# A two-stage graph network: order of the key transposes, the edge sums and the bank clearing in layer 0

### What is the reference?

```python
h = relu(layernorm(x))
# layer 0
scores = sum(Q[dst] * type_matmul(K[src], W_edge, edge_type), -1) / sqrt(128) * mu[edge_type]
attn = exp(scores - segment_max(scores, dst)[dst]) / (segment_sum(...)[dst] + 1e-10)
x = x + segment_sum(V[src] * attn[:, None], dst)
# layer 1, edge part: needs nothing of layer 0
tw = tanh(relu(layernorm(edge_time[:, None] @ ta_w1 + ta_b1)) @ ta_w2 + ta_b2)
a_edge = (tw @ g_ew * g_att_edge).sum(-1)            # 4 heads, 2 convolutions: 8 rows
loop_a_edge = segment_sum(a_edge, dst) / max(deg, 1) # edge value of each node's own loop
# layer 1, node part
h = relu(layernorm(x)); h = layernorm(relu(h @ ip_w1 + b)) @ ip_w2 + b; ...
x = x + gat_conv(gat_conv(h, a_edge, loop_a_edge), a_edge, loop_a_edge)
```

### What does the change do?

- First walk: the keys of the next group are transposed before the edge terms instead of after them, and no longer across the border of a super; in the last super each group's keys are transposed at its own start. The last two supers are waited for by quarters.
- Softmax: the score transposes stand before the last edge terms, and the load of x stands ahead of the first walk's loop. ScalarE clears the accumulator and makes the negated scores.
- Edge sums: no scan stands inside the carry steps; two stand before the second walk, five in its loop and one behind it. The softmax sum has a carry of its own. The border tiles (`over`) are made after the loop. The corrections and the reordering copy of the edge rows stand behind the norm; their store and gathers follow.

```diff
-        raw9 = node[0:Q, 0:H3 * ROW].rearrange("p (h c) -> p h c", c=ROW)
-        sum9 = node[0:Q, H3 * ROW:2 * H3 * ROW].rearrange("p (h c) -> p h c", c=ROW)
+        SX, SM, SZ = (node[0:Q, i * ROW:(i + 1) * ROW].unsqueeze(1) for i in (7, 8, 9))
+        sums = node[0:Q, 10 * ROW:18 * ROW].rearrange("p (h c) -> p h c", c=ROW)
...
+        unit = cut(8 * SUP * P, NW).rearrange("p (b f) -> p b f", f=P)
+        by_edge = ring[0:Q, 8 * SUP * P + NW:8 * SUP * P + NW + H2 * ROW]
...
+
+        def ahead(gg, last):
+
+            return (gg + 1) % GPS != 0 and not (last and gg >= GPS)
 
...
-                if last and h == 1:
+                if last:
                     for q in range(GPS):
-                        sp.wait_ge(S(f"late{q}"), 64)
+                        sp.wait_ge(S(f"late{q}" if h else f"row{q}"), 64)
...
+            sp.wait_ge(S("zero_out"), 32)
+            load_x()
...
-                sp.dma_start(raw9[lo:hi, 0:H2, :], aedge_d.rearrange("h (q c) -> q h c", c=ROW)[lo:hi, :, :]).then_inc(S("ae_in"), 16)
+                sp.dma_start(sums[lo:hi, :, :], aedge_d.rearrange("h (q c) -> q h c", c=ROW)[lo:hi, :, :]).then_inc(S("ae_in"), 16)
...
             sp.wait_ge(S("mae1"), 1)
-            sp.dma_start(ends_d.rearrange("(q c) h -> q (c h)", c=ROW),
-                         raw9[:, 0:H2, :].rearrange("p h c -> p (h c)")).then_inc(S("ends_out"), 16)
-            sp.dma_start(den_d.rearrange("(q c) a -> q (c a)", c=ROW), sum9[:, H2, :]).then_inc(S("ends_out"), 16)
+            sp.dma_start(den_d.rearrange("(q c) a -> q (c a)", c=ROW), SZ[:, 0, :]).then_inc(S("ends_out"), 16)
...
-            sp.wait_ge(S("ends_out"), 32)
-            load_x()
             sp.wait_ge(S("x1"), 1)
             sp.dma_start(x1_d, nodes[0].rearrange("p b f -> p (b f)")).then_inc(S("x1_out"), 16)
+            sp.wait_ge(S("mae1"), 2)
+            sp.dma_start(ends_d.rearrange("(q c) h -> q (c h)", c=ROW), by_edge).then_inc(S("ends_out"), 16)
...
-                                                S(f"late{j // TPR}" if last and h == 1 else f"got{h}"), 16)
+                                                S((f"late{j // TPR}" if h else f"row{j // TPR}") if last else f"got{h}"), 16)
...
-            pool.wait_ge(S("ends_out"), 32)
+            pool.wait_ge(S("ends_out"), 16)
...
                                         bass.IndirectOffsetOnAxis(ap=endi[0:n, b:b + 1], axis=0)).then_inc(S("sums_in"), 16)
+            pool.wait_ge(S("ends_out"), 32)
             for b in range(NB):
...
+                    if gg == 0 or not ahead(gg - 1, last):
+                        take_keys(g, gg, first)
                     act.wait_ge(S("m1"), g + 1)
                     if not f:
                         act.wait_ge(S("m2"), g - 1)
                     act.activation(hid[gg % 2], bank(4), ACT.Relu, bias=tacol[:, 0:1]).then_inc(S("relu"), 1)
-                    if not (last and gg == 2 * GPS - 1):
+                    if ahead(gg, last):
                         take_keys(g + 1, gg + 1, first)
                     act.wait_ge(S("m2"), g + 1)
...
+            act.wait_ge(S("score"), Q)
+            act.wait_ge(S("ae"), Q)
+
+            def clear(banks):
+                for i in banks:
+                    n = min(512, NWP - i * 512)
+                    a = act.activation(bank(i)[:, 0:n], zero[:, 0:n], ACT.Copy)
+                a.then_inc(S("cleared"), 1)
+
+            clear(range(1, 7))
             act.wait_ge(S("xm"), 1)
-            act.activation(raw9[:, H2, :], raw9[:, H2, :], ACT.Exp).then_inc(S("exp"), 1)
-
-
+            act.activation(SX[:, 0, :], SX[:, 0, :], ACT.Exp).then_inc(S("exp"), 1)
+            act.wait_ge(S("sm0"), 1)
+            clear([0])
+            act.activation(nsc[:, :], sc[:, :], ACT.Copy, scale=-1.0).then_inc(S("nsc"), 1)
             act.wait_ge(S("nsc"), 1)
...
-            def carried(k, n, tile, back):
+            def carry_ends(k, n, tile, back):
 
                 pe.wait_ge(S("local"), k + 1)
                 pe.transpose(bank(7)[0:n, 0:Q], tile[:, :, 0 if back else ROW - 1], ident[0:Q, 0:Q]).then_inc(S("carT"), 1)
+
+            def carry_back(k, n, back):
                 pe.wait_ge(S("carS"), k + 1)
                 pe.transpose(bank(7)[0:Q, P:P + n], carry[0:n, 1:Q + 1] if back else carry[0:n, 0:Q],
                              ident[0:n, 0:n]).then_inc(S("carB"), 1)
+
+            def carried(k, n, tile, back):
+                carry_ends(k, n, tile, back)
+                carry_back(k, n, back)
 
...
-                if last and h == 1:
-                    pe.wait_ge(S(f"late{gg - GPS}"), 64)
+                if last:
+                    pe.wait_ge(S(f"late{gg - GPS}" if h else f"row{gg}"), 64)
...
+                    if gg == 0 or not ahead(gg - 1, last):
+                        turn_keys(i, gg, first, last)
                     if gg % 2 == 0:
 
                         _, w = nc.values_load_multi_w_load_instructions(
                     if not (first and gg < 1):
                         pe.wait_ge(S("relu"), g)
                     pe.matmul(bank(4), lhs16[:, :], rateb[h][:, gg % GPS * ROW:(gg % GPS + 1) * ROW], start=True, stop=True).then_inc(S("m1"), 1)
+                    if ahead(gg, last):
+                        turn_keys(i, gg + 1, first, last)
                     if not (first and gg < 1):
                         if not (first and gg < 2):
                             pe.wait_ge(S("ae"), g - 1)
                         edge_terms(g - 1, gg + 1)
-                    if gg < 2 * GPS - 1:
-                        turn_keys(i, gg + 1, first, last)
-                    elif not last:
-                        turn_keys(i + 1, 0, False, False)
                     pe.wait_ge(S("kT_sb"), g + 1)
                     if not (first and gg < 2):
                         pe.wait_ge(S("score"), g - 1)
             pe.wait_ge(S("qtpad"), 1)
...
-            pe.wait_ge(S("ae"), Q - 1)
-            edge_terms(Q - 1, 1)
-
-
             pe.wait_ge(S("score"), Q)
+            pe.wait_ge(S("kT_sb"), Q)
             for k in range(TPR):
                 t = pe.transpose(bank(0)[0:Q, k * P:(k + 1) * P], sc[:, k:T:TPR], ident[:, :])
             t.then_inc(S("scT"), 1)
-            carried(0, 1, sum9[:, H2 - 1:H2, :], False)
-            carried(1, 1, sum9[:, H2:H3, :], True)
+            pe.wait_ge(S("ae"), Q - 1)
+            edge_terms(Q - 1, 1)
+            carried(0, 1, SM, False)
+            carried(1, 1, SZ, True)
             pe.wait_ge(S("exp"), 1)
             for k in range(TPR):
-                t = pe.transpose(bank(0)[:, k * Q:(k + 1) * Q], raw9[:, H2, k * P:(k + 1) * P], ident[0:Q, 0:Q])
+                t = pe.transpose(bank(0)[:, k * Q:(k + 1) * Q], SX[:, 0, k * P:(k + 1) * P], ident[0:Q, 0:Q])
             t.then_inc(S("wb"), 1)
 
             def blocks(t):
 
 
             pe.wait_ge(S("b0"), 1)
-            pe.wait_ge(S("cleared"), 1)
+            pe.wait_ge(S("cleared"), 2)
 
             def walk2(s, k, round_):
                 pe.wait_ge(S(f"v_in{k}"), 16 * round_)
...
-                    carried(2, H3, sum9, False)
+                    carried(2, 1, SZ, False)
...
+            carry_ends(3, H2, sums, False)
             pe.wait_ge(S("over"), 1)
             pe.wait_ge(S("v_over"), 16 * (NB - 1))
             for b in range(NB - 1):
                 mm = pe.matmul(acc[:, (b + 1) * P:(b + 2) * P], over[:, b, :], kv_over[:, b, P:KV], start=False, stop=True, skip_group_check=True)
             mm.then_inc(S("sum"), 1)
-
-
-            turn(1, NG, lambda b: nodes[1][:, b, :])
+            carry_back(3, H2, False)
+
+
...
-            def carry_over(n, tile, masks, row_masks, start, ops, back, meanwhile=()):
+            def carry_run(n, row_masks, start, ops, back):
 
                 k = carries[0]
                 carries[0] += 1
                 end = Q if back else 0
                 c.did(v.memset(carry[0:n, end:end + 1], start))
-                next(meanwhile, None) if meanwhile else None
                 v.wait_ge(S("carT"), k + 1)
                 run, came = carry[0:n, 1 - back:Q + 1 - back], bank(7)[0:n, 0:Q]
                 if back:
                     v.tensor_tensor_scan(run[:, ::-1], row_masks[:, ::-1], came[:, ::-1], start, *ops).then_inc(S("carS"), 1)
                 else:
                     v.tensor_tensor_scan(run, row_masks, came, start, *ops).then_inc(S("carS"), 1)
-                next(meanwhile, None) if meanwhile else None
-                v.wait_ge(S("carB"), k + 1)
+
+            def carry_fix(n, tile, masks, ops):
+
+                v.wait_ge(S("carB"), carries[0])
                 for h in range(n):
                     c.did(v.scalar_tensor_tensor(tile[:, h, :], masks, bank(7)[0:Q, P + h:P + h + 1], tile[:, h, :], *ops))
                 c.wait()
+
+            def carry_over(n, tile, masks, row_masks, start, ops, back):
+                carry_run(n, row_masks, start, ops, back)
+                carry_fix(n, tile, masks, ops)
...
```

(124 more changed lines are left out.)

### Where does the old version spend its time?

How to read it: one execution, slowest core, us unless ns; L and a number is a source line. 1 busy time by engine, 2 the same in 40 slices (tenths; PEclk the granted TensorE clock), 3 DMA queues, 4 the chain that set the end, 5 groups by cost and what they waited for, 6 DMA issues and landing times.

```text
span 2176.8 us, 33743 instructions
## 1 busy us (share of the span) xinstructions
PE 1449.8 (67%) x9664; PEld 1102.0 (51%) x9665; DVE 1402.4 (64%) x3915; ACT 674.7 (31%) x1007; POOL 1423.0 (65%) x1501
## 2 busy tenths in 40 slices
PE   5977877878775596756641687855666505888554
PEld 2643433434342495555640677754555405777553
DVE  5835333433335896769988777745689877777457
ACT  2323333333332462457740000000577601000004
POOL 1356777777775370077777777777677777777772
PEclk9999999999998798866555899977556557999875
DMA  4986555555556574045552422221255525222211
GB/s 119 369 292 170 153 162 152 166 167 150 167 169 193 170 246 136 1 131 142 141 136 62 140 53 53 54 52 29 92 144 139 146 67 166 54 53 54 53 41 31
DMA packets 155816, 273.10 MB, mean 125 GB/s; under 512 B 31497, under 2 KB 99874, under 8 KB 147135
## 3 DMA queue, kind: packets, MB, share of 16 engines
q1 hardware_dynamic: 100658, 153.38, 22.2%
q0 software_dynamic: 53344, 114.46, 20.0%
q10 hardware_dynamic: 1722, 4.07, 0.8%
HBM read 194.33 MB, written 77.45 MB: 125 GB/s over the span
## 4 chain that ended last, share of the span: by engine, by line
PE 31%; DVE 18%; POOL 17%; DMA 14%; issue 10%; ACT 8%; SPq 1%; DVEq 0%; POOLq 0%; ACTq 0%
PE ps L1024 12%; POOL ring L557 10%; DMA src<-lo_d 8%; POOL ring L627 6%; DVE ring L1894 4%; PE ps L1039 4%; ACT oh L801 3%; ACT oh L803 3%; PE ps L980 2%; DVE node L1229 2%; DVE wk L1905 2%; DMA ring<-kv_table,idx 2%; PE ps L940 2%; PE ps L911 2%; PE ps L951 2%
## 5 line engine op out<-in xcount | busy, mean ns | idle before, releaser
L627 POOL DMA_INDIRECT ring<-row_table,idx x832 | 809.7, 973 | 253.6 <-issue 247.5
L1024 PE MATMUL ps<-ring,wk 128*128 128x128 f32 x3328 | 449.7, 291 | 175.6 <-DVE wk L1905 164.4
L1024 PEld LDWEIGHTS ps<-ring,wk 128*128 128x128 f32 x3328 | 411.2, 200 | 213.9 <-issue 212.9
L557 POOL DMA_INDIRECT ring<-kv_table,idx x416 | 394.0, 947 | 128.9 <-issue 124.8
L1905 DVE TENSOR_SCALAR wk<-iota,relbT 128x256 f32<-128x256 f32 x832 | 275.6, 378 | 153.7 <-PE ps L1024 152.6
L1140 PE MATMUL ps<-A,oh 128*128 128x100 bf16 x2496 | 204.2, 268 | 126.4 <-ACT oh L803 124.0
L1140 PEld LDWEIGHTS ps<-A,oh 128*128 128x128 bf16 x2496 | 183.8, 132 | 146.5 <-issue 115.5
L1663 DVE SCALAR_TENSOR_TENSOR ps<-iota,relT,ps 128x128 f32<-128x128 f32 x416 | 121.0, 353 | 137.0 <-PE ps L980 137.0
L1827 DVE TENSOR_REDUCE weights<-wk 128x800 f32 (+1 forms) x104 | 163.9, 1576 | 0.1
L1654 DVE COPY ring<-ps 8x512 f32<-8x512 f32 x103 | 69.9, 679 | 145.3 <-PE ps L940 145.3
L831 ACT ACTIVATE ps<-weights 128x512 f32<-128x512 f32 (+1 forms) x8 | 4.1, 516 | 505.3 <-DVE ring L1894 505.3
(11 more groups left out here) (317 smaller groups left out, 2144.9 us busy)
## 6 DMA issues: line engine op xcount, KB each, us to landing
v_spill<-ring SPq DMA_DIRECT2D x26, 1024.0 KB, 5.7
ring<-v_spill SPq DMA_DIRECT2D x26, 1024.0 KB, 5.0
src<-lo_d SPq DMA_DIRECT2D x104, 256.0 KB
kv_table<-ring SPq DMA_DIRECT2D x16, 1024.0 KB, 4.5
ring<-row_table,idx POOLq DMA_INDIRECT x832, 2.5
kv_table<-node SPq DMA_DIRECT2D x8, 1024.0 KB, 5.6
ring<-kv_table,idx POOLq DMA_INDIRECT x440, 4.3
starts_d<-node SPq DMA_DIRECT2D x2, 1664.0 KB
```

What stands on the lines that cost most here:

```text
L557: pool.indirect_dma_start(kv_buf[h][:, j, :], None, kv_table, bass.IndirectOffsetOnAxis(ap=idx[:, h * SUP + j:h * SUP + j + 1], axis=0)).t ...
L627: pool.indirect_dma_start(rows[:, s, j, :], None, row_table[l], bass.IndirectOffsetOnAxis(ap=idx[:, s * SUP + j:s * SUP + j + 1], axis=0)) ...
L1024: mm = pe.matmul(acc[:, ds(block * P + half * P, P)], onehot[:, half * P:(half + 1) * P], row, start=False, stop=True, skip_group_check=True)
```

### What were the times without the change?

| | before |
|---|---|
| time, median of 3 | 2179.68 us |
| profiled execution, its time / its span | 2178.87 us / 2176.8 us |
| mean granted clock of TensorE | 0.816 |
| PE busy | 1449.8 us (67%) |
| DVE (VectorE) busy | 1402.4 us (64%) |
| ACT (ScalarE) busy | 674.7 us (31%) |
| POOL (GpSimd) busy | 1423.0 us (65%) |
| gathers of the first walk (L557), 416 of them | 394.0 us busy, 128.9 us idle before them, 124.8 of that "issue" |
| first and last of these gathers start at | 130.3 us / 662.3 us |

### Faster or slower?

Faster: a run takes 1.1% less time than it did.

The changed kernel takes 2157.07 us (median of 4 runs, 2156.35 to 2157.41) against 2179.88 us before (4 runs): a ratio of 0.9885, 95% interval 0.987 to 0.9899, or 22.8 us less. The profiled execution took 2156.35 us, with a span of 2154.3 us.

The account below looks back on a forecast made before the run. The prediction took GpSimd's 416 gathers to bound the first walk, and summed gains and cost over the kernel: 5 + 10 + 20 - 8.5 = 26.5 us less, 2153 us, range 2141 to 2167.

Parts of the forecast that it names:

- Second walk: 20 us forecast: Second walk: 20 of TensorE's 31.6 us idle, mostly waits for VectorE's late one-hots, go; five scans fit VectorE's slack.
- the 4 us charged to the border tiles: End of the second walk: border tiles, now behind the last one-hots, cost some 4 us.
- the strongest way to a slower kernel: Second walk, unbroken: TensorE's clock drops for half of 104.1 us, adding about 52 us, near 2205 us; slower given 0.04.
- Softmax: 10 us forecast: Before the second walk: the maximum no longer waits for edge rows and ScalarE clears; 10 us gained.
- First walk: 5 us forecast: First walk's tail: edge terms come earlier for the edge-row load, and the last four groups lose small gaps; 5 us gained.
- only its tail counts: First walk, bound by GpSimd: moved transposes shorten TensorE's round, not the walk; gain only after the last gather.
- Behind the norm: 8.5 us of cost forecast: Behind the norm: 5.5 us for VectorE's corrections and copy plus 3 us for the gathers into ncol.
- 5.5 us were put on the path: Behind the norm: eight corrections and the copy hold VectorE 9.3 us, 5.5 on the path, as TensorE works meanwhile.
- 3 us were given to the gathers into `ncol`: Behind the norm: the 25 gathers end about when their values are needed, costing 3 us more.

### Why was the prediction right, and where a step missed?

**The main cause.** The forecast was 2153 us, and 2157.07 us was measured; the direction and most of the size came out. The kernel became faster mainly because VectorE's edge work no longer stands between the one-hot tiles that TensorE waits for in the second walk. From the walk's first product to the first node update it took 132.7 us before and 109.2 us after, 23.5 us less. With the border tiles, the edge scans and the corrections put back into its first six supers, and no transfer moved, the stretch took 125.8 us; with the border tiles alone put back, 116.7 us. A rival by which the moved transfers had done it would have left both at 109. So of the 23.5 us, 16.6 came back with VectorE's work (1.2 of these in the first 96 products, ahead of the first pause), and 6.9 did not: the kernel before also made a reordering copy of 3.9 us there and showed 8.2 us of issue between its border tiles, where the runs with them put back showed 0.8, and neither of the two was tried.

**Second walk: 20 us forecast, 23.5 measured.** The forecast was that 20 of TensorE's 31.6 us of idle time go. The idle time was misread: 9.2 of the 31.6 us stood ahead of the walk's first product and belong to the softmax. Inside the walk it fell from 22.4 us to 2.8, which is 19.6 us, so that the 20 came out is in part luck: the 4 us charged to the border tiles behind the loop were not there either, as they were done at 798.4 us, and the walk's last product started at 801.4. The term that was missing is the products themselves. They took 100.1 us instead of 104.1, and the mean granted clock over the walk was 0.99 (698 to 808 us) instead of 0.92 (713 to 841 us in the kernel before). A drop of the clock was named as the strongest way to a slower kernel; with the pauses gone it rose.

**Softmax: 10 us forecast, 11.4 measured.** The forecast was that the maximum no longer waits for the edge rows' way through DRAM, and that ScalarE clears the accumulator. From the last product of keys and queries to the second walk it took 32.0 us before and 20.6 after. With the wait put back ahead of the maximum's carry it took 28.8 us, so the wait explains 8.2 us of the 11.4. What ScalarE's clearing gave of the rest was not tried.

**First walk: 5 us forecast, 3.5 measured, and by another way.** The step that failed is that the new place of the transposes shortens TensorE's round "but not the walk; only its tail counts". The walk is bound by GpSimd's gathers, but they had stood once, for 4.7 us, for transposed keys, and the new order removed that: the last gather started at 657.4 us instead of 662.3. With the old order put back the stall was there again, 6.7 us long, and the last gather started at 664.5. The tail from there to the last product of keys and queries, in turn, lost 1.4 us: it took 20.0 us instead of 18.6, and 18.6 again with the old order put back. The load of the rates landed only 5.6 us earlier than before (659.8 against 665.4), and TensorE had stood 7.79 us for it. The first group behind that wait ran at a granted clock of 0.50 (660 to 667 us) and took 7.2 us, the next one 3.8. In the kernel before, TensorE had stood only 1.6 us for the rates, and the clock stayed at 1.00.

**Behind the norm: 8.5 us of cost forecast, 13.6 measured.** This is the term that was mis-sized most. Of VectorE's 9.2 us of corrections and copy 5.5 us were put on the path; 7.4 were on it: by the end of the norm 39.4 us were won (1.0 of it since three small steps on the gathered values now come later), and by the scaling behind the input network's first layer only 32.0 (it starts at 859.96 us, before at 891.92). Then 3 us were given to the gathers into `ncol`, and it was 7.2: the store that they wait for took 11.31 us to land, for which the sum held no row. Without the gathers the next stage began 6.7 us earlier and the kernel took 2149.7 us. From there to layer 1's first one-hot 1.5 us were lost (47.9 us instead of 46.4), and 0.8 us behind it. Their cause was not shown. TensorE's clock is a candidate for the 1.5 us: its mean over that stretch was 0.77 before and 0.64 after.

**The sum.** By stages 3.5 + 11.4 + 23.5 - 13.6 = 24.8 us were won when the input network's second layer was reached; 2.3 us of it were gone by the end, which is why the spans differ by 22.5 us. The forecast had 5 + 10 + 20 - 8.5 = 26.5 us. The misses partly cancelled, so the nearness of the total to the measured one is in part luck.

### What carries over to other kernels?

Work that an in-order engine does between the pieces that feed TensorE can cost about its own time (24 border tiles of 7.2 us put in there cost 7.5 us) and nothing at another place (behind the loop they cost none): count how many pieces the consumer holds in hand, and spread the rest in portions smaller than the producer's slack. Work moved off one path must be followed to its own reader: here the chain correction, copy, store, gathers became the critical one, and a store's landing time belongs in the sum as much as the engine's time. And an engine that shows no idle time on average can still have stood once, where the loop begins; look for the single long wait.

### What did the runs show of the hardware?

A small load was slow behind a large one. The rates are 72 KB, and took 11.90 us to land right behind the 1536 KB of edge rows that the same engine had issued at 647.45 us; in the kernel before it was 12.23 us, behind the same load. No run moved the two apart, so that the one delayed the other is not shown by a run. The Trainium skill, in "DMA: Bandwidth & Descriptors", section "Queues, rings and completion order", has it that a DMA engine takes the descriptors of a ring in the ring's order; by that rule the small load waits for the large one, and the two landing times agree with it.

TensorE's clock after a pause shows in the stretches of the changed kernel behind the wait for the gathers (us, then busy time and count of PE, PEld, DVE, ACT and POOL, then granted clock, DMA share, GB/s):

```profile
877.00:884.00 7.00, 5.78 (x49) 5.56 (x49) 0.00 (x0) 0.00 (x0) 4.42 (x5) 1.00 0.14 5
884.00:891.00 7.00, 0.00 (x0) 0.00 (x0) 6.09 (x34) 0.00 (x0) 0.00 (x0) 0.60 0.00 0
891.00:898.00 7.00, 4.85 (x24) 4.86 (x24) 4.46 (x30) 2.81 (x6) 0.00 (x0) 0.50 0.00 0
898.00:905.00 7.00, 6.05 (x51) 5.96 (x50) 5.20 (x31) 3.59 (x9) 2.56 (x3) 0.92 0.16 40
```

The clock was full (2.4 GHz) while TensorE worked, fell while it stood, and was at its lower level (1.2 GHz) for the first products after that. The Trainium skill, in "TensorE: Matmul & The Clock Gate", section "What's actually happening", says that the throttled state is the default and that activity releases it; the four rows agree. With the gathers left out the clock fell too (0.62 from 884 to 891 us), with a pause of 3.67 us, and the time from the input network's second layer to layer 1's first one-hot stayed at 47.6 us.
